# One unmasked q projection per batch for both V and z, with the mask and the three-way bf16 split on GpSimd

### What is the reference?

```python
xt = jnp.transpose(x, (0, 2, 1))                 # x: (8, 128, 256), mask: (8, 256) of 0 and 1
q = xt @ Wq.T
qh = q.reshape(B, T, NH, dk).transpose(0, 2, 1, 3)   # NH = 8 heads, dk = 16
scores = scale * jnp.einsum('bhqd,bhkd->bhqk', qh, qh)
cmask = mask[:, None, None, :]
rmask = mask[:, None, :, None]
logits = (scores * cmask + (1.0 - cmask) * NEG) * rmask
attn = jax.nn.softmax(logits, axis=-1)
ctx = jnp.einsum('bhqk,bhkd->bhqd', attn, qh)
ctx = ctx.transpose(0, 2, 1, 3).reshape(B, T, D)
out = jnp.transpose(ctx @ Wo.T, (0, 2, 1))
# then: gate and up matmuls (256 -> 1024), up * relu(gate)^2, norm, down matmul (1024 -> 256), + x
```

### What does the change do?

- One float32 matmul a batch projects the unmasked x with a head-minor Wq (laid out so on the host). ScalarE copies the result to `qt`.
- V: two float32 transposes of `qt` on TensorE in place of the token-major projection. It is made two steps ahead, with z, so `v_sb` has four buffers in place of two.
- z: GpSimd multiplies `qt` by the mask and makes the three bf16 parts with two copies and two subtractions (`split_z`), each waiting for the one before.
- Gone are the two TensorE subtractions a batch, ScalarE's three copies of parts, the masking of x on GpSimd, the reordering of Wq on VectorE and the negated identity.
- In GpSimd's order `split_z(0)` stands ahead of the two operations that make `mask_rows`, `split_z(1)` ahead of the memsets of `stack`, and the three `ternary` calls stand among the later `split_z` calls.

The semaphores' declarations, the renaming of the mask's tile in its load, and VBUFS = 4 are left out.

```diff
@@ -53,12 +54,10 @@
 
         ident = sb("ident", [P, P])
         ident_b = sb("ident_b", [P, P], BF16)
-        minus_ident = sb("minus_ident", [P, P], BF16)
         ones = sb("ones", [P, P])
         x_all = sb("x_all", [P, B, T])
-        xm = sb("xm", [P, B, T])
+        mask_all = sb("mask_all", [P, B, T])
         wq = sb("wq", [P, D])
-        wq_dh = sb("wq_dh", [P, DK, HEADS])
         wo = sb("wo", [P, D])
         gain = sb("gain", [P, I])
         mask_bt = sb("mask_bt", [B, T])
...
@@ -74,7 +73,10 @@
         consts = sb("consts", [P, 2])
 
         zt = [sb(f"zt{p}", [P, 3, T], BF16) for p in range(2)]
-        v_sb = [sb(f"v_sb{p}", [P, TT, HEADS, VW]) for p in range(2)]
+        qt = [sb(f"qt{p}", [P, T]) for p in range(2)]
+        z_sb = sb("z_sb", [P, T])
+        z_rest = sb("z_rest", [P, T])
+        v_sb = [sb(f"v_sb{n}", [P, TT, HEADS, VW]) for n in range(VBUFS)]
 
         stack = [sb(f"stack{p}", [P, 2, 2, HH, T], BF16) for p in range(2)]
         neg_max = sb("neg_max", [P, HEADS, TT])
...
@@ -106,13 +108,13 @@
         LG = [psum[:, 2, :], psum[:, 3, :]]
         PV = psum[:, 4, :]
         CQ = psum[:, 5, :]
-        ZP = psum[:, 6, 0:T]
+        QP = psum[:, 6, 0:T]
         VP = psum[:, 6, T:2 * T]
         MT = psum[0:2 * HH, 7, 0:T // 2].bitcast(BF16)
         CT = psum[:, 7, T:2 * T]
         WS = psum[:, 5, 0:3]
         turned = CQ.rearrange("p (n w) -> p n w", w=VW)
-        v_cols = [v_sb[p][:, :, :, 0:DK].rearrange("p k h d -> p (k h) d") for p in range(2)]
+        v_cols = [v_sb[n][:, :, :, 0:DK] for n in range(VBUFS)]
 
 
         GT = [psum[:, 0, :], psum[:, 1, :]]
...
@@ -306,28 +308,18 @@
 
         @block.tensor
         def _(pe):
-            def project(far, b):
-
-                if far is not None:
-                    pe.wait_ge(xm_done, 3 if 2 <= far < 4 else 4 if far >= 4 else far + 1)
-                    if far > 0:
-                        pe.wait_ge(part_done[2], far)
-                elif b is not None:
-                    pe.wait_ge(part_done[2], B)
-                if b is not None and b > 0:
-                    pe.wait_ge(v_done, b)
-                if far is not None:
-                    mm = pe.matmul(ZP, wq_dh[:, :, :].rearrange("p d h -> p (d h)"), xm[:, far, :], start=True, stop=True)
-                if b is not None:
-                    for k in range(TT):
-                        mm = pe.matmul(VP[:, k * D:(k + 1) * D], x_all[:, b, k * P:(k + 1) * P], wq[:, :],
-                                       start=(far is None and k == 0), stop=True, skip_group_check=True)
-                mm.then_inc(proj_done, 1)
-
-            def subtract_part(far, s):
-                pe.wait_ge(part_done[s], far + 1)
-                pe.matmul(ZP, minus_ident[:, :], zt[far % 2][:, s, :], start=False, stop=True,
-                          skip_group_check=True).then_inc(rest_done[s], 1)
+            def project(far):
+
+                pe.wait_ge(x_in[min(far, 2)], DMA)
+                if far > 0:
+                    pe.wait_ge(v_done, far)
+                pe.matmul(QP, wq[:, :], x_all[:, far, :], start=True, stop=True).then_inc(proj_done, 1)
+
+            def turn_q(far):
+                pe.wait_ge(qt_done, far + 1)
+                for k in range(TT):
+                    mm = pe.transpose(VP[:, k * P:(k + 1) * P], qt[far % 2][:, k * P:(k + 1) * P], ident[:, :])
+                mm.then_inc(vt_done, 1)
 
             def scores(b, h):
                 if h % HH == 0:
...
@@ -361,7 +353,7 @@
                     if g == 0 and b > 0:
                         pe.wait_ge(pv_copied, b)
                 for j in range(HH):
-                    mm = pe.matmul(PV[j * VW:(j + 1) * VW, g * T:(g + 1) * T], v_sb[b % 2][:, k, g * HH + j, :],
+                    mm = pe.matmul(PV[j * VW:(j + 1) * VW, g * T:(g + 1) * T], v_sb[b % VBUFS][:, k, g * HH + j, :],
                                    probs[:, g * HH + j, k, :], start=(k == 0), stop=(k == TT - 1))
                 if k == TT - 1:
                     mm.then_inc(pv_done, 1)
...
@@ -424,10 +416,10 @@
                             times_v(old, 1, h - 1)
                         if h == 3:
                             turn_pv(old)
-                    if h == 2 and b is not None:
-                        project(far, b)
-                    if h in (4, 6) and far is not None:
-                        subtract_part(far, h // 2 - 2)
+                    if h == 2 and far is not None:
+                        project(far)
+                    if h == 4 and far is not None:
+                        turn_q(far)
                     if h in (5, 6) and prev is not None:
                         times_v(prev, 0, h - 5)
                     if h == 6 and old is not None:
...
@@ -442,17 +434,14 @@
             pe.wait_ge(ident_done, 1)
             pe.wait_ge(ident_b_done, 1)
             pe.wait_ge(wq_in, DMA)
-            pe.wait_ge(wq_dh_done, 1)
-            pe.wait_ge(minus_ident_done, 1)
             for far in (0, 1):
-                project(far, None)
-                subtract_part(far, 0)
-                subtract_part(far, 1)
+                project(far)
+                turn_q(far)
             pe.wait_ge(ones_done, 1)
             sum_up(0)
             scores(0, 0)
             step(0)
-            pe.wait_ge(v_ones_done, 2)
+            pe.wait_ge(v_ones_done, VBUFS)
             step(1)
             pe.wait_ge(wo_in, DMA)
             for s in range(2, B + 1):
...
@@ -536,20 +525,18 @@
                     act_e.wait_ge(pv_done, 2 * (b - 1) + h // HH + 1)
                 act_e.activation(probs[:, h, :, :].rearrange("p k q -> p (k q)"), LG[h % 2], ACT.Exp, scale=SCALE).then_inc(probs_done, 1)
 
-            def take_v(b):
-                act_e.wait_ge(proj_done, b + 3)
-                if b >= 2:
-                    act_e.wait_ge(pv_done, 2 * (b - 1))
-                act_e.activation(v_cols[b % 2], VP.rearrange("p (n d) -> p n d", d=DK), ACT.Copy).then_inc(v_done, 1)
-
-            def take_part(far, s):
-                if s == 0:
-                    act_e.wait_ge(proj_done, far + 1)
-                    if far >= 2:
-                        act_e.wait_ge(z_stored[far % 2], STORES * DMA * (far // 2))
-                else:
-                    act_e.wait_ge(rest_done[s - 1], far + 1)
-                act_e.activation(zt[far % 2][:, s, :], ZP, ACT.Copy).then_inc(part_done[s], 1)
+            def take_q(far):
+                act_e.wait_ge(proj_done, far + 1)
+                if far >= 2:
+                    act_e.wait_ge(z_done, far - 1)
+                    act_e.wait_ge(vt_done, far - 1)
+                act_e.activation(qt[far % 2][:, :], QP, ACT.Copy).then_inc(qt_done, 1)
+
+            def take_v(far):
+                act_e.wait_ge(vt_done, far + 1)
+                if far >= VBUFS:
+                    act_e.wait_ge(pv_done, 2 * (far - VBUFS + 1))
+                act_e.activation(v_cols[far % VBUFS], VP.rearrange("p (k d h) -> p k h d", k=TT, h=HEADS), ACT.Copy).then_inc(v_done, 1)
 
             def place_max(b, c):
                 act_e.wait_ge(mt_done, 2 * b + c + 1)
...
@@ -584,10 +571,10 @@
                 for h in range(HEADS):
                     if h == 3 and old is not None:
                         copy_pv(old)
-                    if h == 3 and b is not None:
-                        take_v(b)
-                    if h in (3, 5, 7) and far is not None:
-                        take_part(far, h // 2 - 1)
+                    if h == 3 and far is not None:
+                        take_q(far)
+                    if h == 5 and far is not None:
+                        take_v(far)
                     if prev is not None:
                         exp(prev, h)
                         if h == 0:
...
@@ -600,8 +587,8 @@
                     copy_attn(old)
 
             for far in (0, 1):
-                for part in range(3):
-                    take_part(far, part)
+                take_q(far)
+                take_v(far)
             for s in range(B + 1):
                 if s in (3, 5):
                     sum_abs(s // 2)
...
@@ -711,8 +698,6 @@
                     second_max(b, 1)
 
             dve.memset(ones[:, :], 1.0).then_inc(ones_done, 1)
-            dve.wait_ge(wq_in, DMA)
-            dve.tensor_copy(wq_dh[:, :, :], wq[:, :].rearrange("p (h d) -> p d h", h=HEADS)).then_inc(wq_dh_done, 1)
             dve.wait_ge(w_in[0], 2 * DMA)
             dve.tensor_reduce(w_sums[:, 0:1], w_raw[:, 0, :], AX_X, ALU.add, apply_absolute_value=True).then_inc(w_summed, 1)
             mean_abs(0)
...
@@ -819,8 +804,24 @@
 
         @block.gpsimd
         def _(pool):
-            def masked_x(first, last):
-                pool.tensor_tensor(xm[:, first:last, :], x_all[:, first:last, :], xm[:, first:last, :], ALU.mult).then_inc(xm_done, 1)
+            def split_z(far):
+
+                parts = zt[far % 2]
+                pool.wait_ge(qt_done, far + 1)
```

(56 more changed lines are left out.)

### What does the profiler show before the change?

How to read it: one execution, slowest core, us unless ns; L and a number is a source line. 1 busy time by engine, 2 the same in 40 slices (tenths; PEclk the granted TensorE clock), 3 DMA queues, 4 the chain that set the end, 5 groups by cost and what they waited for, 6 DMA issues and landing times.

```text
span 172.2 us, 2855 instructions
## 1 busy us (share of the span) xinstructions
PE 122.1 (71%) x882; PEld 67.9 (39%) x886; DVE 119.3 (69%) x241; ACT 103.3 (60%) x205; POOL 68.2 (40%) x106
## 2 busy tenths in 40 slices
PE   0361948999979699696999999753696456763273
PEld 0121515656554365363555444311443323332141
DVE  0150797577646976457586824399999999999951
ACT  2130124678787587874677787887378666785220
POOL 2862089000000930008600001088658596686700
PEclk9999995699999999998799999999659995699555
DMA  5997880365636626426022002000000000000000
GB/s 123 310 276 201 268 253 25 107 221 182 211 118 215 202 63 212 147 94 188 17 92 95 6 30 93 0 2 4 2 16 15 30 0 30 30 8 30 30 30 30
DMA packets 16223, 17.24 MB, mean 100 GB/s; under 512 B 1344, under 2 KB 12112, under 8 KB 16208
## 3 DMA queue, kind: packets, MB, share of 16 engines
q1 hardware_dynamic: 16208, 17.06, 32.1%
HBM read 12.26 MB, written 4.73 MB: 99 GB/s over the span
## 4 chain that ended last, share of the span: by engine, by line
PE 50%; DVE 19%; issue 12%; DMA 8%; ACT 7%; SPq 2%; DVEq 0%; ACTq 0%
PE psum L352 9%; PE psum L364 9%; PE psum L339 9%; PE psum L508 4%; DVE y_round L776 4%; PE psum L486 4%; DVE act L752 3%; PE psum L320 3%; DMA w_raw<-wd_t 3%; PE psum L323 3%; ACT y_int_t L635 2%; PE psum L400 2%; DMA wq<-wq_t 2%; PE psum L496 2%; PE psum L385 2%
## 5 line engine op out<-in xcount | busy, mean ns | idle before, releaser
L660 DVE TENSOR_REDUCE neg_max<-psum 128x2 f32<-128x512 f32 x64 | 42.7, 687 | 24.2 <-PE psum L339 24.0
L537 ACT ACTIVATE probs<-psum 128x512 f32<-128x512 f32 x64 | 37.4, 593 | 14.3 <-PE psum L352 13.7
L339 PE MATMUL psum<-stack 96*128 96x256 bf16 x128 | 27.4, 304 | 4.9 <-DMA stack<-image 4.0
L352 PE MATMUL psum<-stack 99*128 99x256 bf16 x128 | 26.4, 293 | 2.6 <-ACT probs L537 2.6
L879 POOL TENSOR_TENSOR acts_g<-act,gain 128x1024 f32<-128x1024 f32 x8 | 18.8, 2349 | 12.3 <-DVE act L752 5.6
L828 POOL TENSOR_SCALAR w_raw<-w_raw,w_scale 128x2048 f32<-128x2048 f32 x3 | 5.9, 1975 | 41.8 <-DVE w_scale L694 41.8
L884 POOL TENSOR_TENSOR tok<-tok 128x1 f32<-128x1 f32 x40 | 11.6, 290 | 25.0 <-DMA gain<-subln 21.1
L364 PE MATMUL psum<-probs,v_sb 128*32 128x256 f32 x256 | 20.7, 398 | 0.0
L508 PE MATMUL psum<-w_int,y_int_t 128*128 128x256 bf16 x64 | 11.7, 345 | 10.3 <-ACT y_int_t L635 10.3
L486 PE MATMUL psum<-w_int,x_int_t 128*128 128x512 bf16 x60 | 17.4, 439 | 1.4 <-ACT x_int_t L614 0.9
L339 PEld LDWEIGHTS psum<-stack 96*128 96x128 bf16 x128 | 13.2, 108 | 9.4 <-DMA stack<-image 5.1
(11 more groups left out here) (73 smaller groups left out, 195.0 us busy)
## 6 DMA issues: line engine op xcount, KB each, us to landing
stack<-image SPq DMA_DIRECT2D x32, 192.0 KB, 2.8
image<-zt SPq DMA_DIRECT2D x16, 128.0 KB, 2.8
image<-zt SPq DMA_DIRECT2D x8, 192.0 KB, 2.8
w_raw<-wg_t SPq DMA_DIRECT2D x2, 512.0 KB, 5.5
w_raw<-wu_t SPq DMA_DIRECT2D x2, 512.0 KB, 5.2
w_raw<-wd_t SPq DMA_DIRECT2D x2, 512.0 KB, 5.1
out<-out_sb SPq DMA_DIRECT2D x8, 128.0 KB, 1.7
x_all<-x SPq DMA_DIRECT2D x1, 768.0 KB, 8.0
```

The lines of the kernel that those rows point to most:

```text
L339: mm = pe.matmul(SC[h % 2][:, q * T:(q + 1) * T], two[0:KZ, STAT, h % HH, q * P:(q + 1) * P], two[0:KZ, MOV, h % HH, :], start=True, stop= ...
L352: mm = pe.matmul(LG[h % 2][:, k * T:(k + 1) * T], two[0:KL, STAT, h % HH, k * P:(k + 1) * P], two[0:KL, MOV, h % HH, :], start=True, stop= ...
L537: act_e.activation(probs[:, h, :, :].rearrange("p k q -> p (k q)"), LG[h % 2], ACT.Exp, scale=SCALE).then_inc(probs_done, 1)
L660: dve.tensor_reduce(neg_max[:, h, :], SC[h % 2].rearrange("p (q k) -> p q k", q=TT), AX_X, ALU.max, negate=True).then_inc(max_done, 1)
```

### How fast was the old version?

| | before |
|---|---|
| median of three runs | 176.9 us (174.58 to 179.14) |
| profiled execution, its own time | 173.95 us |
| its span | 172.2 us |
| PE busy | 122.1 us (71%) |
| DVE busy | 119.3 us (69%) |
| ACT busy | 103.3 us (60%) |
| POOL busy | 68.2 us (40%) |

### What happened to the run time?

Slower: a run takes 1.3% more time than it did.

The changed kernel took 177.4 us against 176.94 us (medians); the ratio of the times is 1.0126, 95% interval 1.0071 to 1.018: 0.7 to 1.8% slower, about 2.2 us. Single executions of either kernel spread over 6.6 to 8.1 us, so the ratio is taken over the faster ones of twenty executions of each; by the medians of all twenty the change costs only 0.5 us, so its size is less certain than the interval says. The profiled execution of the changed kernel (its own time 180.18 us, span 178.4 us) is one of its longer ones: its span is not to be set against the 172.2 us of before as a whole.

The account below looks back on a forecast made before the run. The prediction took a start-up chain of short operations and attention steps where TensorE and ScalarE wait for each other as the bounds: 176.9 + 5 (start-up) - 4.5 (steps) + 0.5 (splits) = 177.9 us, range 174.0 to 182.0.

Parts of the forecast that it names:

- The start-up: Up to the first stack load: memsets behind both splits end near 18.6 us, so that load starts 5 us later.
- 3.3 us for a split: GpSimd's start-up: five operations on 128x256, one multiplication at 0.71 us and narrower casts less, so about 3.3 us a split.
- no later step absorbs a late start: Behind the start-up: nothing in step 0 can absorb the 5 us by which the first stack load is later.
- The gain in the steps: Attention, six steps: 0.5 to 0.7 us each, from 0.76 us less ScalarE copying and about 0.45 us real TensorE time.
- Steps 6 and 7: Last two attention steps, which keep no projection at all: 0.6 us back in each, 1.2 us together.
- The sum of the steps' gain: All attention steps: 0.5 to 0.7 us over six steps plus 1.2, 4.5 us back, before the 0.5 us charge.
- The splits beside VectorE: Attention steps: GpSimd's splits run beside VectorE's small maxima and may hold them up, charged 0.5 us.

### Why was the prediction right, and where its steps missed?

The forecast was 177.9 us, a loss of 1.0 us, most likely within 2% of the kernel before; measured were 177.4 us as the median and 1.3% slower (interval 0.7 to 1.8%) as the ratio, about 2.2 us. The main cause is the start-up: the change put GpSimd's two splits ahead of its memsets of the stack's constant rows, the memsets ended at 17.95 us in place of 10.99, and the first scores came 4.55 us later (21.11 against 16.56 us). With the memsets alone moved ahead of the first split the same kernel was 1.8% faster than the kernel before (ratio 0.982, interval 0.9741 to 0.9899). The kernel before with seven more memsets in its start-up, and nothing else changed, was 3.3% slower (interval 2.2 to 4.4%). That the forecast came so near in number is partly luck, as the steps below show.

- **The start-up: right in mechanism and nearly in size.** The prediction had the memsets end at 18.6 us and 5 us of delay; measured 17.95 and 4.55. It took 3.3 us for a split, and the timeline shows 3.15 us (6.93 to 10.08 us), since a cast took 0.40 us where a subtraction took 0.67. About 3.1 us of the 4.55 go away when the memsets are moved; the other 1.5 us, the longer way of z over GpSimd, stay. Its claim that no later step absorbs a late start held too: with the lengthened start-up of the kernel before, steps 0 to 2 took 29.66 us against 29.69.
- **The gain in the steps: ascribed in part to the wrong engine.** The prediction took 0.5 to 0.7 us a step: 0.45 us for TensorE, and more for ScalarE's copies, since the two wait for each other. In step 5, at full clock on both sides, the gain was 0.83 us. Of this 0.44 us lies behind ScalarE's sum over a weight matrix and matches the fall of TensorE's busy time (9.18 to 8.73 us). The other 0.38 us lies ahead of it: before the change ScalarE waited there for the load of the weights, afterwards it didn't, and the prediction has no such term. With ScalarE's two copies put back into the kernel with early memsets the step stayed at 10.24 us; with TensorE's V products and two bf16 products put back there it went to 11.13 us. ScalarE had been busy 9.24 of 11.08 us in that step, the same share as TensorE (9.18), but its copies set nothing. A busy share did not tell which engine's relief would count.
- **Steps 6 and 7: mis-sized.** The prediction took 0.6 us from each, because no projection is left there. Step 7 went from 8.81 to 8.65 us: 0.16. TensorE's busy time fell by 0.34 us only (8.56 to 8.22), and half of that turned into waiting. Step 6 can't be read alone: it went from 12.10 to 11.37 us, but ran at a mean clock of 0.86 before and 1.00 after, and in the profiled execution of the changed kernel one stack load took 4.9 us to land where the median is 2.9, and held TensorE up for 1.1 us.
- **The sum of the steps' gain: its size stays open.** It was to be 4.5 us less 0.5. The measured ratio, a loss of 2.2 us with 4.55 us lost at the start, leaves 2.3 us for the steps. The ratio of the kernel with early memsets, a gain of 3.2 us with about 1.5 to 2.3 us lost at the start, leaves 4.7 to 5.5. Two profiled executions lie between: from the first scores to the end of the attention 90.6 us before (execution of 173.95 us), and 87.7 us in the changed kernel with early memsets and ScalarE's copies put back (171.69 us). Of these 2.9 us step 5 gives 0.84, step 4 gives 0.20 and step 7 gives 0.15, all at full clock; steps 0 to 3 give 0.05, with a low stretch of the clock on both sides. The largest part, 1.7 us in step 6, comes with a clock of 1.00 in place of 0.86. So the gain a step at equal clock was mostly smaller than forecast, and what the clock gave was in no term of the sum.
- **The clock moved, and the prediction left it out.** In the three kernels with the old amount of TensorE work (before, lengthened start-up, TensorE's work put back) the granted clock over steps 0 to 2 was 0.88 to 0.89, 1.00 in step 3 and 0.86 in step 6. In the four with less it was 1.00 over steps 0 to 2 and 0.76 to 0.86 in step 3; in step 6 it was 1.00 in three of them and 0.74 in one. Steps 0 to 3 together took 42.52 us after, against 40.62 before. Part of this is not the clock: in step 3 ScalarE waited 1.6 us for a weight load in the changed kernel, and 0.3 to 0.7 us in the three kernels with early memsets and less TensorE work. The pattern over seven profiled executions shows that the low stretch moved; why was not tested. The Trainium skill, page "TensorE: Matmul & The Clock Gate", section "What's actually happening", says that the throttled clock is the default and that activity releases it. The trace agrees so far as both low stretches read here follow a wait of TensorE: TensorE was busy 0.09 of the 2 us from 24 us in the kernel before, whose clock then fell, and 0.94 of the 2 us from 50 us after, ahead of its fall at 52 us. But 0.56 of the 2 us from 28 us in the changed kernel was followed by no fall, so these rows do not settle it.
- **The splits beside VectorE: charged 0.5 us, and not settled.** With splits of 16 columns in place of 256 in the kernel with early memsets the ratio was 0.9796 beside 0.982, too near to tell. Step 5 took 10.24 us with both. Steps 0 to 2 took 28.48 us with full splits and 26.97 with narrow ones, both at full clock. The five short operations set when GpSimd's long ternary operation begins, and with full splits a small VectorE subtraction beside it took 1.92 us in place of 0.20 and left TensorE idle for 1.45. The kernel before had the same meeting, with TensorE idle for 2.5 us, and the mean of that subtraction was 304 ns in both, so by these rows the change lost nothing here against it. In the whole time the charge was not isolated.

### What carries over to other kernels?

When work moves to an engine that was idle on average, list what stands behind it in that engine's own order during start-up: here four memsets that had slack before the change were worth 3.1 us of the loss, and to move them into idle time cost nothing. Before counting the relief of an engine, put its work back alone and look at one steady step at equal clock: here ScalarE and TensorE were equally busy, and only TensorE's work set the step. Then cut that step at its waits: nearly half of its gain was a load that landed in time. Compare steps only where the granted clock is the same.

### What did the runs show of the hardware?

A GpSimd memset of 3 partitions by 1024 bf16 elements took 0.95 us, one of 128 partitions by 256 float32 elements 0.31 us: its time went with the elements of a partition, not with how much was written. And a VectorE operation of 0.20 us took 1.92 us beside a long GpSimd one, ending with it. The timeline of the changed kernel (start us, us, engine, line, operation, tiles):

```profile
24.69 0.20 DVE L664 TENSOR_TENSOR max_part<-neg_max,max_part 128x8 bf16<-128x8 f32 x1
...
28.19 1.97 POOL L829 TENSOR_SCALAR w_raw<-w_raw,w_scale 128x2048 f32<-128x2048 f32 x1
28.28 1.92 DVE L664 TENSOR_TENSOR max_part<-neg_max,max_part 128x8 bf16<-128x8 f32 x1
```

The Trainium skill, page "SBUF — State Buffer", section "SBUF: two separate sides", calls the port pair that VectorE and GpSimd share "an **exclusive lock**, not a bandwidth split", held for the whole instruction. The trace agrees: 1.92 us beside an operation of 1.97 us. The short operations of a split took 0.40 to 0.73 us each; step 5 took 10.24 us with them and with ones of 16 columns, so there they cost nothing. That this is because of their length was not tested apart.
